# A decoder layer on one core: a new order of work on TensorE, ScalarE, VectorE and GpSimd within each head slot

### Which function is being tuned?

```python
# x: (16, 256, 128); ctx: (16, 64, 96), taken as 1024 keys that every query attends to
# 1. state-space block: I = 256 channels, N = 16 states, R = 64
hs, gate = split(x @ in_proj_w.T)
u = silu(conv(hs) + conv_b)                       # four taps
dt, Bm, Cm = rmsnorm pieces of u @ x_proj_w.T     # 64, 16 and 16 wide
dt = softplus(dt @ dt_proj_w.T + dt_proj_b)
h[t] = exp(dt * A) * h[t-1] + (dt * u) * Bm       # a scan over the tokens, for each state
y = (sum over states of h * Cm + u * D) * silu(gate)
x = layernorm(x + y @ out_proj_w.T)
# 2. cross attention: 8 heads of 128
sim = q @ k.T * SCALE
sim = (sim - mean) * 1.5 + mean
x = layernorm(x + softmax(sim) @ v @ Wout + bout)
# 3. experts: sigmoid router, best 2 of 8
out = sum_e cw[:, e] * (square(relu(x @ W1[e])) @ W2[e])
x = layernorm(x + out)
```

### Which lines change?

Each engine does the same operations on the same data. Their order within a head slot changes, and some calls that stood under one condition are now apart. On PE, `rows` and the scores 1 and 2, the expert products, `weigh_values`, `row_sums` and single projections move. On ACT, the sigmoid and softplus chains, the row copy and the decays move; on DVE, the row maximum, the routing, the convolution's second half, `xn` and the norms; on GpSimd, three calls at the end of a slot. Cut to its core (in each part the old place and the new place of a call):

```diff
 # PE
-                    if valid(jf) and h == 3:            # group_mean product, before queries
                     if valid_head(g + LEAD) and h < HEADS - 1:
                         queries(i, g, h, nh)
+                    if valid_head(g + 2):
+                        rows(g + 2)
                     if valid_head(g):
                         scores(g, hd, 0)
-                    if valid(jf) and h == 0:            # gate projection
...
-                    if valid_head(g):
-                        scores(g, hd, 1)
-                    if valid_head(g + 2):
-                        rows(g + 2)
                     if valid_head(g - 1):
                         weigh(g - 1, (hd - 1) % HEADS, 2, pairs)
+                    if valid(jf) and h == 3:            # group_mean product
+                    if valid_head(g - 1):
                         weigh(g - 1, (hd - 1) % HEADS, 3, pairs)
...
-                    if experts and (p == 0 or not last(je)):
-                        expert_hidden(je, p)
+                    if valid(jf) and h == 0:            # gate projection
+                    if valid_head(g):
+                        scores(g, hd, 1)
                     if valid(js) and h == 6:            # out projection of y
...
                         row_gaps(g + LEAD, nh, 0)
                         row_sums(g + LEAD, nh, 0)
+                    if valid_head(g - 2) and h % 2 == 1:
+                        weigh_values(i, g, h, hd, pairs)
                     if valid(jx) and h == 4:            # transposes of x2
-                    if valid_head(g):
-                        scores(g, hd, 2)
-                    if valid_head(g - 2):
+                    if experts and (p == 0 or not last(je)):
+                        expert_hidden(je, p)
+                    if valid_head(g - 2) and h % 2 == 0:
                         weigh_values(i, g, h, hd, pairs)
                     if valid_head(g + LEAD) and h < HEADS - 1:
                         row_gaps(g + LEAD, nh, 1)
-                        row_sums(g + LEAD, nh, 1)
                     if valid_head(g):
                         weigh(g, hd, 0, pairs)
+                    if valid_head(g + LEAD) and h < HEADS - 1:
+                        row_sums(g + LEAD, nh, 1)
...
+                    if valid(jn) and h == 7:            # in projection; was last in the slot
+                    if valid_head(g):
+                        scores(g, hd, 2)
+                    if valid(jf) and h == 3:            # step projection; was after scores 3
                     if valid_head(g):
                         scores(g, hd, 3)
 # ACT
                     decay_part(0)
-                    if valid(jf) and h == 6:            # Abs, Exp, Ln of the gate
+                    if valid_head(g + 2):               # copy of the row into q_hi; was before q_hi, after exp 0
                     if valid_head(g):
                         exp_scores(g, hd, 0)
                     if valid_head(g + LEAD):            # q_hi
+                    if valid(jf) and h == 1:            # Abs, Exp, Ln of the sigmoid; was after exp 1
+                    if valid(jf) and h == 6:            # Abs, Exp, Ln of the gate
                     if valid_head(g + LEAD) and h < HEADS - 1:
                         half_gap(g + LEAD, 0)
+                    decay_part(1)                       # was after the second half_gap
                     if valid_head(g):
                         exp_scores(g, hd, 1)
...
+                    if valid(jf) and h == 4:            # Abs, Exp, Ln of the step; was after decay_part(2)
                     if valid_head(g):
                         exp_scores(g, hd, 2)
 # DVE
-                    if valid(jf) and h == 3:            # xn, before scan_part(0)
                     scan_part(0)
                     if valid_head(g + LEAD):            # q_lo
                     read_part(0)
                     add_part(0)
+                    if valid(jf) and h == 1:            # sg; was after scan_part(1)
+                    if valid(jf) and h == 3:            # xn
                     if valid_head(g + LEAD):
                         row_max(g + LEAD, 0)
+                    if valid(jf) and h == 0:
+                        convolve(jf, (0, 1))
...
                     scan_part(1)
+                    if valid_head(g + LEAD):
+                        row_max(g + LEAD, 1)
+                    if valid(jx) and h == 5:            # routing from tied_earlier on; was before scan_part(1)
                     read_part(1)
-                    if valid_head(g + LEAD):
-                        row_max(g + LEAD, 1)
...
                     read_part(2)
+                    if valid(jf) and h == 0:
+                        convolve(jf, (2, 3))
                     if experts:                         # accumulation of acc2
-                    if valid(jf) and h == 0:
-                        convolve(jf, (2, 3))
                     add_part(2)
```

More of the change, by code:

```diff
@@ L560, in iteration @@
                         queries(i, g, h, nh)
-                    if experts and (p == 0 or not last(je)):
-                        expert_hidden(je, p)
+                    if valid(jf) and h == 0:
+                        pe.wait_ge(mb_drained, front_base(jf) + 1)
+                        values_read(g - 2)
+                        for ct in range(CT):
+                            m = mm(mb[:, L * ct:L * ct + L], in_w[:, I + 128 * ct:I + 128 * ct + 128], x_t[:, :], start=True, stop=True)
+                        m.then_inc(mb_full, 1)
+                    if valid_head(g):
+                        scores(g, hd, 1)
                     if valid(js) and h == 6:
@@ L590, in iteration @@
                         row_gaps(g + LEAD, nh, 1)
-                        row_sums(g + LEAD, nh, 1)
                     if valid_head(g):
                         weigh(g, hd, 0, pairs)
+                    if valid_head(g + LEAD) and h == HEADS - 1:
+                        row_gaps(g + LEAD, nh, 1)
+                    if valid_head(g + LEAD) and h < HEADS - 1:
+                        row_sums(g + LEAD, nh, 1)
+                    if valid_head(g + LEAD) and h == HEADS - 1:
+                        row_sums(g + LEAD, nh, 1)
                     if valid(jf) and h == 2:
@@ L602, in iteration @@
                         m.then_inc(mb_full, 1)
[L603 to L612, removed]
-                    if valid(jf) and h == 3:
[L614 to L625, removed]
                     if valid(jn) and h == 7:
@@ L633, in iteration @@
                         m.then_inc(mb_full, 1)
+                    if valid_head(g):
+                        scores(g, hd, 2)
+                    if valid(jf) and h == 3:
+                        pe.wait_ge(xn_ready, jf + 1)
+                        pe.wait_ge(mb_drained, front_base(jf) + 4)
+                        values_read(g - 1)
+                        for ct in range(CT):
+                            m = mm(mb[:, L * ct:L * ct + L], dt_w[:, 128 * ct:128 * ct + 128], xn[0:R, :], start=True, stop=True)
+                        m.then_inc(mb_full, 1)
+                    if valid_head(g):
+                        scores(g, hd, 3)
+                    if valid(jx) and h == 4:
+                        pe.wait_ge(fb_drained, 6 * jx + 1)
+                        for qt in range(QT):
+                            m = mm(fb[:, E * qt:E * qt + E], x2_t[:, 128 * qt:128 * qt + 128], router_w[:, :], start=True, stop=True)
+                        m.then_inc(fb_full, 1)
+                    if experts:
+                        if last(je) and p < PAIRS - 1:
+                            expert_hidden(je, p + 1)
+                        expert_outs(je, p)
+                    if valid_head(g):
+                        weigh(g, hd, 1, pairs)
             run_pipeline(pe, iteration, fold)
@@ L723, in iteration @@
                     decay_part(0)
+                    if valid(js) and h == 7:
+                        act.wait_ge(mb_full, back_base(js) + 2)
+                        fn(x1_hi[:, :], mb[:, 0:L], ACT.Copy).then_inc(x1_hi_ready, 1)
+                    if valid_head(g + 2):
+                        act.wait_ge(row_full, g + 3)
+                        fn(q_hi[CD:CD + 1, h, :], sums[CD:CD + 1, 0:L], ACT.Copy).then_inc(row_ready, 1)
+                    if valid_head(g):
+                        exp_scores(g, hd, 0)
@@ new lines, in iteration @@
+                    if valid(jf) and h == 7:
+                        act.wait_ge(gs_log_ready, jf + 1)
+                        fn(gs[:, :, :], gs[:, :, :], ACT.Exp).then_inc(gs_ready, 1)
+                    if valid_head(g + LEAD):
+                        act.wait_ge(q_full, g + LEAD + 1)
+                        fn(q_hi[0:CD, nh, :], gaps[0:CD, 0:L], ACT.Copy).then_inc(q_hi_ready, 1)
+                    if valid(jf) and h == 2:
+                        act.wait_ge(sg_log_ready, jf + 1)
```

(165 more changed lines are left out.)

102 lines of the change are left out of this document (15 added, 87 removed).

### What does the profiler show before the change?

How to read it: one execution, slowest core, us unless ns; L and a number is a source line. 1 busy time by engine, 2 the same in 40 slices (tenths; PEclk the granted TensorE clock), 3 DMA queues, 4 the chain that set the end, 5 groups by cost and what they waited for, 6 DMA issues and landing times. The chain is left out here.

```text
span 1553.8 us, 23126 instructions
## 1 busy us (share of the span) xinstructions
PE 1350.5 (87%) x5696; PEld 891.7 (57%) x5696; DVE 1291.0 (83%) x3118; ACT 1004.4 (65%) x2202; POOL 497.5 (32%) x389
## 2 busy tenths in 40 slices
PE   4128999999989989898998989899898999999996
PEld 2014556666565656566565656656565665656664
DVE  4988898989978988897998888899888999987333
ACT  4436767677757767675766767577676767665552
POOL 2653423333232422324242232424232242420000
PEclk9557999999999999999999999999999999999997
DMA  7032111030202103020210202121030212100000
GB/s 236 5 115 76 42 64 49 4 117 4 100 21 82 38 4 113 4 86 34 82 38 17 100 4 82 38 82 34 5 115 4 82 34 83 35 4 1 4 1 7
DMA packets 33920, 79.45 MB, mean 51 GB/s; under 512 B 4864, under 2 KB 16448, under 8 KB 33824
## 3 DMA queue, kind: packets, MB, share of 16 engines
q1 hardware_dynamic: 33376, 78.29, 14.9%
q10 hardware_dynamic: 448, 0.20, 0.1%
HBM read 75.86 MB, written 2.62 MB: 51 GB/s over the span
## 5 line engine op out<-in xcount | busy, mean ns | idle before, releaser
L420 PE MATMUL gb<-p_t,ctx 128*97 128x512 f32 x1024 | 516.4, 606 | 0.0
L847 POOL TENSOR_TENSOR db<-dtu,b_all 128x512 f32<-128x512 f32 x256 | 344.2, 1361 | 177.6 <-DVE state L949 174.8
L949 DVE TENSOR_TENSOR_SCAN state<-da,db 128x512 f32<-128x512 f32 x256 | 349.3, 1364 | 37.2 <-issue 18.5
L666 ACT ACTIVATE p_t<-st 128x512 f32<-128x512 f32 x512 | 300.8, 590 | 88.4 <-PE st L412 88.1
L705 ACT ACTIVATE w<-gaps 128x512 f32<-128x512 f32 x256 | 152.5, 596 | 232.4 <-PE gaps L433 228.3
L410 PE MATMUL st<-q_hi,key_hi 97*128 97x512 f32 x512 | 267.6, 523 | 1.6 <-ACT p_t L666 0.6
L675 ACT ACTIVATE da<-dt,a_neg 128x256 f32<-128x256 f32 (+1 forms) x512 | 229.0, 500 | 5.6 <-DVE state L949 4.4
L433 PE MATMUL gaps<-key_gap,q_hi 96*128 96x512 f32 x256 | 134.3, 525 | 84.9 <-DVE q_lo L1049 83.0
L411 PE MATMUL st<-q_lo,key_hi 97*128 97x512 f32 x512 | 206.9, 404 | 0.0
L420 PEld LDWEIGHTS gb<-p_t,ctx 128*97 128x97 f32 x1024 | 155.3, 168 | 88.2 <-issue 71.3
L412 PE MATMUL st<-q_hi,key_lo 97*128 97x512 f32 x512 | 205.7, 402 | 0.0
(11 more groups left out here) (146 smaller groups left out, 2043.7 us busy)
## 6 DMA issues: line engine op xcount, KB each, us to landing
b_all<-bc_rows SPq DMA_DIRECT2D x64, 512.0 KB, 4.3
c_all<-bc_rows SPq DMA_DIRECT2D x64, 512.0 KB, 6.1
x_t<-in_x_t SPq DMA_DIRECT2D x16, 128.0 KB, 2.1
x_tok<-in_x SPq DMA_DIRECT2D x16, 128.0 KB, 2.1
out<-out_tok SPq DMA_DIRECT2D x16, 128.0 KB, 4.4
w<-in_w SPq DMA_DIRECT2D x2, 512.0 KB, 6.8
p_t<-in_wq_t SPq DMA_DIRECT2D x1, 512.0 KB, 6.0
p_t<-in_wo SPq DMA_DIRECT2D x1, 512.0 KB, 7.3
```

The source lines that it names most:

```text
L420: m = mm(gb[0:CD + 1, :], ctx_1[:, kt, :], p_t[:, kt, :, :].rearrange("p a q -> p (a q)"), start=kt == 0, stop=kt == KT - 1)
L666: fn(p_t[:, CH * (h % 2) + c, :, :], st[c % 2][:, :].rearrange("p (a q) -> p a q", a=2), ACT.Exp).then_inc(p_ready, 1)
L847: tt(db[:, n % RING], dtu[:, :, :], b_all[:, n:n + 1, :].to_broadcast([128, CT, L]), ALU.mult).then_inc(db_ready, 1)
L949: v.tensor_tensor_scan(state[:, :], da[:, n % RING].rearrange("p c t -> p (c t)"), db[:, n % RING].rearrange("p c t -> p (c t)"), 0.0, ALU ...
```

### How long did it take before?

| what | value |
|---|---|
| measured, median of 3 runs | 1555.38 us (1555.21 to 1556.72) |
| the profiled execution, its own time | 1555.65 us |
| its span | 1553.8 us |
| PE busy | 1350.5 us, 87% |
| DVE busy | 1291.0 us, 83% |
| ACT busy | 1004.4 us, 65% |
| GpSimd (POOL) busy | 497.5 us, 32% |
| mean granted TensorE clock | 0.939 |

### Faster or slower?

Run time went down by 4.8%.

The changed kernel takes 1480.38 us (median; 1479.2 to 1483.7), against 1555.71 us for the kernel before in the same comparison: a ratio of 0.9518, with a 95% interval of 0.9502 to 0.9535. That is 75 us, or 4.8%, faster. The profiled execution took 1479.2 us and its span is 1477.3 us.

What follows compares the result with a forecast made beforehand. Neither PE (about 92% busy) nor DVE (88%) was a pure bound; they hand work to each other. Gains 1.3 + 0.5 + 0.5 + 0.3, less 0.9 and 0.5: near 1.2 us an iteration, 16 us over 13; 1539 us, range 1508 to 1572.

Steps and rivals of the forecast that it cites:

- The term for convolve and xn: On DVE: convolve(2, 3) before the expert accumulation in h == 0 gains 1.3 us, xn behind q_lo in h == 3 0.5 us.
- The term for the row maximum: On DVE: the row maximum ahead of read_part(1) and the routing chain removes its wait, 0.5 us an iteration.
- The cost for the expert products: On PE: expert products no longer cover waits for q_lo and y; costs 0.9 us in h == 0, 0.5 in h == 5 and 6.
- the other side: Gaps too early for DVE, sigmoid stalls its maximum in h == 1: 1583 us; chance of over 0.2% slower 0.29.
- the end without scans: The last 150 us of the kernel are PE work alone and stay as they are.

### Why was the prediction wrong?

**The direction held, the size did not.** It forecast 1539 us with a range of 1508 to 1572 us. The kernel took 1480.4 us, 28 us below the range. Its sum was 1.2 us gained in an iteration of the pipeline; nine iterations of the trace show 5.7 us each (90.5 to 84.8 us).

**The main cause of the gain is that the new orders of TensorE, ScalarE and VectorE fit each other, which takes idle time and half clock from TensorE.** TensorE's new order alone made the kernel 5.5% slower, VectorE's alone 3.1%, ScalarE's alone 0.7%; TensorE's and ScalarE's together made it 0.5% faster, and with VectorE's, 4.8%. Over nine iterations with the same 3187 products, TensorE's idle time fell from 67.1 to 34.6 us and its busy time from 747.6 to 728.7 us, which together are the 51.4 us saved there. The prediction priced the moves one at a time, each against one wait of the trace before, and added them. VectorE's order with only one of the other two wasn't run.

**Step that failed first: the clock was left out.** The prediction put no term for the half clock into its sum, though the profile before showed a mean granted clock of 0.939. In the slot h == 0 the timeline before showed score products at 0.63 us right behind TensorE's wait of 2.95 us, and at 0.39 us some microseconds later. Before, nine iterations held 54.6 us of half clock (1.2 GHz), all of it beginning at idle time of TensorE in h == 0 and h == 3; after, they hold 13.7 us. TensorE's busy time for the same products fell by 18.9 us, which is 2.1 us of the 5.7 us an iteration. When 20 products without use filled the idle time of h == 0 in the kernel before, the half clock fell to 6.8 us and the kernel took 1536.5 us, 1.1% less. The Trainium skill's page "TensorE: Matmul & The Clock Gate", section "Terms", puts the penalty at the time spent at the reduced clock times the share of pulses held back, here a half. By that rule 47.8 us less of half clock should give 23.9 us, an estimate; the nine iterations got 17.3 us shorter, so here it came out too high. That part of the slow stretches isn't on the path that sets the time would explain it, but isn't shown.

**The term for convolve and xn was mis-sized, and it isn't a fixed sum.** Two moves of VectorE were priced together at 1.8 us an iteration: the convolution's second half ahead of the expert accumulation in h == 0, and xn behind q_lo (what is left of the queries beyond their rounded part q_hi) in h == 3. Made alone in the kernel before, the two cost 0.4% (1562.0 us): VectorE's wait for the expert outputs went from 11.5 to 1.8 us, but VectorE then waited 31.1 us for ScalarE's q_hi (14.0 us before), and the half clock grew to 85.3 us in nine iterations. In the changed kernel ScalarE hands q_hi on early enough (VectorE waits 2.3 us for it), and undoing the same two moves there cost 38 us (1515.7 us): TensorE's wait in h == 3 rose from 0.84 to 1.60 us and the half clock from 13.7 to 41.0 us.

**The term for the row maximum was too small.** It was priced at its wait of 0.5 us an iteration in the trace before. But `rows`, TensorE's transposes of that maximum, now stands ahead of the scores. With the new orders on TensorE and ScalarE alone it waited 19.4 us in 900 us; with the maximum back at its old place in the changed kernel, the kernel lost 22 us. A wait in the old trace gives the price of a hand-over only while the one who waits stays where it is.

**The cost for the expert products came with TensorE's new order alone, and went once ScalarE's was added.** The prediction took off 0.9 us for h == 0 and 0.5 us for h == 5 and 6, since the six expert products no longer cover TensorE's waits for q_lo and for y, the state block's output, both made by VectorE. With TensorE's new order alone the wait in h == 0 did grow, from 2.97 to 3.73 us. With ScalarE's new order added it was 2.15 us, and in the changed kernel it is 2.12 us; there is none in h == 5, the one in h == 7 fell from 0.57 to 0.32 us, and in h == 6 the wait for y went from 0.69 to 0.77 us. Products moved from ahead of a wait to behind it cost nothing here once what is waited for came earlier too, and in h == 0 it was ScalarE's order that brought this.

**A slip in the sum for the other side.** The way to a slower kernel was given as 0.9 us in one slot and 0.5 us in each of three others, together 2.4 us an iteration. Over the 13 iterations of the forecast that is 31 us and 1587 us, not the 1583 us given.

**What held:** that the wait for q_lo was the largest wait of TensorE, that the one in h == 3 would shrink (1.91 to 0.84 us, where 0.5 us less was forecast), and that the end without scans would stay: from the last queries made in h == 7 to the end of the span it is 124.1 us before and 124.7 us after.

### What carries over to other kernels?

Where three engines run fixed orders and wait for each other in every slot, a new order of one of them can't be judged by itself: measured alone, each of these cost time, and together they gave 4.8%. Idle time of TensorE should be priced with the half clock that follows it; here the clock's part was 18.9 us beside 32.5 us of idle time, and extra products without use in the gap gave 1.1% by themselves. A move that shows no gain alone may be worth a few per cent once its partner hands over earlier, so it is worth trying again.

### What did the runs show of the hardware?

VectorE got 20.8 us of its busy time back in nine iterations (715.35 to 694.60 us, 1747 instructions in both), without a change to any of them. GpSimd's busy time in them rose by about the same, 20.7 us (274.52 to 295.21 us, 216 instructions). The product y, with both inputs in SBUF, is one that shows how. The timeline before, and then after:

```profile
699.80 1.28 POOL L880 TENSOR_TENSOR dtu<-dt,u 128x512 f32<-128x512 f32 x1
...
699.98 1.64 DVE L1042 TENSOR_TENSOR y<-ysum,gate 128x512 f32<-128x512 f32 x1
```

```profile
838.53 0.80 DVE L1037 TENSOR_TENSOR y<-ysum,gate 128x512 f32<-128x512 f32 x1
...
838.86 1.59 POOL L893 TENSOR_TENSOR dtu<-dt,u 128x512 f32<-128x512 f32 x1
```

Where GpSimd's product started 0.18 us ahead of it, y took 1.64 us; where y started ahead of that product, it took 0.80 us and GpSimd's product 1.59 us in place of 1.28 us. The one y that no GpSimd product overlapped took 0.68 us, in both kernels. Its mean over the run went from 1545 to 877 ns. The scans, with two inputs in SBUF as well, took 1.23 us on average where no GpSimd product overlapped them and 1.60 us where one did (163 and 93 of them, before); the mean of all went from 1364 to 1304 ns, while that of GpSimd's product db went from 1361 to 1456 ns. The product of the state with c_all, of whose two inputs one is in PSUM, stayed within 672 to 700 ns. The Trainium skill, "SBUF — State Buffer", section "Who interferes with whom", says that a VectorE instruction with two SBUF inputs contends with a GpSimd instruction that reads SBUF, and that issue order decides who blocks; the trace agrees in both, with y at 1.64 us and at 0.80 us. What this part is worth in time wasn't isolated: with the new orders on TensorE and ScalarE alone VectorE's busy time had already fallen to 700.35 us, and the kernel was only 0.5% faster.

The first scan of a loop iteration starts some 2 us late, with nothing that the profile shows to wait for (18.5 us in 9 before, 18.8 us in 9 after). The written-out iterations show no such gap and were shorter before the change too: 86 us against 91 us. In the loop it stands right ahead of the longest wait of TensorE, the one in h == 0: 2.97 us before and 2.12 us after. In the first iteration written out behind the loop that wait is 1.00 us before and 0.17 us after, so most of what is left of it goes with this gap. That the gap comes from the jump back is likely by its place, but it wasn't tried.
